# Moving two products of an expert stage to GpSimd and a quarter of its row one-hots to ScalarE

## What was changed

VectorE no longer multiplies the one-hots of b by the low part of the weights: GpSimd does it, in place (`low`). ScalarE copies the sums of the scatter out of PSUM (`copies`), and GpSimd multiplies them with `acts` in SBUF (`products`); the factor 4096 moves into ScalarE's copies of the merged weights and of the result. ScalarE makes one-hots 0 to 7 of the 32 of a, each in two steps, the absolute difference from the digit and then relu(1 - that), between its copies of scores. VectorE makes the digits, the one-hots of b and the high product after six of the eight pairs of searches (`expand`), and at the end of the turn only one-hots 8 to 31. TensorE and ScalarE place two heads of queries ahead of the transposes, two ahead of the merges and four, with the statistics, behind them.

```diff
 LOW = -3.0e38
+MIDDLE = 6
+BY_ACT = 8
...
+near = [sb(f"f_near{n}", [KR, KT * GT], FP16) for n in range(2)]
+digit = sb("f_digit", [KR, BY_ACT + 1])
...
         def scatter(g):
+            pe.wait_ge(S_["wlow"], g + 1)
+            pe.wait_ge(S_["hot"], BY_ACT * (g + 1))
...
-                    pe.wait_ge(S_["prod"], 2 * G * g + 2 * G + 1)
+                    pe.wait_ge(S_["copied"], 2 * G * g + 1)
...
             if more:
-                queries(g + 2)
+                queries(g + 2, range(0, 2))
             transposes(g)
             if more:
-                statistics(g + 2)
+                queries(g + 2, range(2, 4))
             merges(g)
             if more:
-                deviations(g + 2)
+                queries(g + 2, range(4, H))
+                statistics(g + 2)
             inner(g)
             if more:
+                deviations(g + 2)
                 scores(g + 2)
             scatter(g)
             final(g)
...
+        def distance(g, a):
+            if a == 0:
+                act.wait_ge(S_["digit"], BY_ACT + 1)
+                hold(act, S_["ostep"], (3 + EB) * g + 3)
+            if a >= 2:
+                hold(act, S_["hot"], BY_ACT * g + a - 1)
+            s_.activation(near[a % 2][:], ea[:], ACT.Abs, bias=digit[:, a:a + 1]).then_inc(S_["near"], 1)
+        def onehot(g, a):
+            hold(act, S_["near"], BY_ACT * g + a + 1)
+            s_.activation(oa[:, :, a, :], near[a % 2][:].rearrange("p (m g) -> p m g", g=QUAD), ACT.Relu,
+                          bias=digit[:, BY_ACT:BY_ACT + 1], scale=-1.0).then_inc(S_["hot"], 1)
+        def onehots(g, between=None):
+            for m in range(U // 2):
+                if between:
+                    between(m)
+                if 1 <= m <= BY_ACT:
+                    onehot(g, m - 1)
+                if m < BY_ACT:
+                    distance(g, m)
+            for a in range(U // 2 - 1, BY_ACT):
+                onehot(g, a)
+        def scores(g, along=None):
+            def evict(at):
+                n = at % 2
+                act.wait_ge(S_["z_mm"], H * g + H + at + 1)
+                act.wait_ge(S_["z_free"], H * g + at + 1)
+                s_.activation(z[:, 2 * at:2 * at + 2, :].rearrange("p u c -> p (u c)"), ps_z[n][:], ACT.Copy).then_inc(S_["z_out"], 1)
+            if along is None:
+                for at in range(U // 2):
+                    evict(at)
+            else:
+                onehots(along, evict)
         def results(g):
             for t in range(G):
                 act.wait_ge(S_["fin"], G * g + t + 1)
                 act.wait_ge(S_["resd"], G * g + t + 1)
-                s_.activation(res[:, t, :], ps_b[1 + t][:, 0:D], ACT.Copy).then_inc(S_["res"], 1)
+                s_.activation(res[:, t, :], ps_b[1 + t][:, 0:D], ACT.Copy, scale=1.0 / WSCALE).then_inc(S_["res"], 1)
+        def copies(g):
+            act.wait_ge(S_["fin"], G * g)
+            for q in range(2 * G):
+                t, n = q // 2, q % 2
+                act.wait_ge(S_["sct"], 2 * G * g + q + 1)
+                s_.activation(hh[:, t, :, n * (P // 2):(n + 1) * (P // 2)],
+                              ps_b[q % 3][:].rearrange("p (b n) -> p b n", b=EB), ACT.Copy).then_inc(S_["copied"], 1)
...
             act.wait_ge(S_["mrg"], g + 1)
-            s_.activation(wh[:], ps_b[0][0:KR, :], ACT.Copy).then_inc(S_["whd"], 1)
+            act.wait_ge(S_["wlow"], g)
+            s_.activation(wh[:], ps_b[0][0:KR, :], ACT.Copy, scale=WSCALE).then_inc(S_["whd"], 1)
...
         def turn(g):
-            queries(g + 2)
+            queries(g + 2, range(0, 2))
             transposed(g)
+            queries(g + 2, range(2, 4))
+            merged(g)
+            queries(g + 2, range(4, H))
             statistics(g + 2)
-            merged(g)
+            inner(g)
             deviations(g + 2)
-            inner(g)
-            scores(g + 2)
+            scores(g + 2, g)
             weights(g + 1)
+            copies(g)
             results(g)
...
             inner(g)
+            onehots(g)
             if g == NGRP - 2:
                 weights(g + 1)
+            copies(g)
...
-        def onehots(g):
-            lk = chain(dve, S_["ostep"], 4 + EB, g)
+        def expand(g):
+            lk = chain(dve, S_["ostep"], 3 + EB, g)
             dve.wait_ge(S_["whd"], g + 1)
             dve.wait_ge(S_["eud"], g + 1)
+            dve.wait_ge(S_["sct"], 2 * G * g)
             lk(v.tensor_scalar(eb[:], eu[:], EB - 1, None, ALU.bitwise_and), wait=False)
             lk(v.tensor_scalar(ea[:], eu[:], 3, None, ALU.logical_shift_right), wait=False)
-            lk(v.tensor_tensor(wl[:], ps_b[0][0:KR, :], wh[:], ALU.subtract))
+            lk(v.scalar_tensor_tensor(wl[:], ps_b[0][0:KR, :], WSCALE, wh[:], ALU.mult, ALU.subtract))
             for b in range(EB):
                 lk(v.tensor_scalar(ob[:, b, :], eb[:], float(b), None, ALU.is_equal), wait=b == EB - 1)
-            lk(v.tensor_tensor(wob[0][:], ob[:], wh[:].unsqueeze(1).to_broadcast([KR, EB, KT * GT]), ALU.mult))
-            v.tensor_tensor(ob[:], ob[:], wl[:].unsqueeze(1).to_broadcast([KR, EB, KT * GT]), ALU.mult)
-            for a in range(EA):
+            v.tensor_tensor(wob[0][:], ob[:], wh[:].unsqueeze(1).to_broadcast([KR, EB, KT * GT]), ALU.mult).then_inc(S_["ones0"], 1)
+        def onehots(g):
+            for a in range(BY_ACT, EA):
                 last = v.tensor_scalar(oa[:, :, a, :], ea[:].rearrange("p (m g) -> p m g", g=QUAD), float(a), None, ALU.is_equal)
             last.then_inc(S_["oh"], 1)
-        HALF_G = P // QUAD // 2
-        def products(g):
-            dve.wait_ge(S_["gelu"], QUAD * (4 * g + 4) + 2 * QUAD)
-            for q in range(2 * G):
-                t, n = q // 2, q % 2
-                dve.wait_ge(S_["sct"], 2 * G * g + q + 1)
-                at = t * (P // QUAD) + n * HALF_G
-                v.scalar_tensor_tensor(hh[:, t, :, n * (P // 2):(n + 1) * (P // 2)],
-                                       ps_b[q % 3][:].rearrange("p (b n) -> p b n", b=EB), 1.0 / WSCALE,
-                                       k.acts[:, :, at:at + HALF_G].rearrange("p b m g -> p b (m g)"),
-                                       ALU.mult, ALU.mult).then_inc(S_["prod"], 1)
         v.nop().then_inc(S_["z_free"], H)
+        for a in range(BY_ACT):
+            v.memset(digit[:, a:a + 1], -float(a)).then_inc(S_["digit"], 1)
+        v.memset(digit[:, BY_ACT:], 1.0).then_inc(S_["digit"], 1)
...
-        def turn(g, first=False, more=True):
+        def turn(g, more=True):
             topk(g + 1, range(0, 1))
             totals(g, 0)
-            if not first:
-                products(g - 1)
             totals(g, 1)
-            topk(g + 1, range(1, 2))
-            totals(g, 2)
-            topk(g + 1, range(2, U // 2))
+            topk(g + 1, range(1, MIDDLE))
+            expand(g)
+            topk(g + 1, range(MIDDLE, U // 2))
             for t in range(G):
                 select(g + 1, t)
             hold(dve, S_["esum"], G * (g + 2))
             if more:
                 invert(g + 2)
             onehots(g)
-        turn(0, first=True)
+        turn(0)
         with dve.Fori(0, (NGRP - 3) // 2) as i:
             for s in range(2):
                 turn(2 * i + 1 + s)
         turn(NGRP - 2, more=False)
         totals(NGRP - 1, 0)
-        products(NGRP - 2)
         totals(NGRP - 1, 1)
-        totals(NGRP - 1, 2)
+        expand(NGRP - 1)
         onehots(NGRP - 1)
-        products(NGRP - 1)
...
+        def lows(g):
             for n in range(2):
                 hs = slice(n * H // 2, (n + 1) * H // 2)
                 hold(pool, S_["q_out"], 3 * (H * g + (n + 1) * H // 2) + 6)
                 g_.tensor_tensor(ql[:, hs, :], qT[:, hs, :], qh[:, hs, :], ALU.subtract).then_inc(S_["qls"], 1)
+        def prepare(g):
...
+        def keepers(g):
+            g_.tensor_scalar(kept[:], cr2[:], LOW / 2, None, ALU.is_lt).then_inc(S_["wgtd"], 1)
         def normalise(g):
-            pool.wait_ge(S_["expd"], 2 * (g + 1))
-            hold(pool, S_["mstep"], 3 * (g + 1))
-            g_.tensor_scalar(kept[:], cr2[:], LOW / 2, None, ALU.is_lt).then_inc(S_["wgtd"], 1)
-            g_.tensor_tensor(wgt[:], wgt[:], bc(zsum[:], PAIRS), ALU.mult).then_inc(S_["wgtd"], 1)
             hold(pool, S_["wgtd"], 2 * g + 1)
             g_.tensor_tensor(em[:], kept[:], ecand[:], ALU.mult).then_inc(S_["masked"], 1)
+            pool.wait_ge(S_["expd"], 2 * (g + 1))
+            hold(pool, S_["mstep"], 2 * (g + 1))
+            g_.tensor_tensor(wgt[:], wgt[:], bc(zsum[:], PAIRS), ALU.mult).then_inc(S_["wgtd"], 1)
             hold(pool, S_["wgtd"], 2 * g + 2)
             hold(pool, S_["masked"], 2 * g + 1)
             g_.tensor_tensor(wm[:], kept[:], wgt[:], ALU.mult).then_inc(S_["masked"], 1)
+        HALF_G = P // QUAD // 2
+        def products(g):
+            pool.wait_ge(S_["gelu"], QUAD * (4 * g + 4) + 2 * QUAD)
+            for q in range(2 * G):
```

(46 more changed lines are left out.)

## The program it belongs to

```python
q = (hidden_states @ Wq.T + bq).reshape(b, s, H, QD)          # H = 8 heads, QD = 128
# layer norm of q over QD, then two halves, each normalised
s0 = einsum('bshq,eq->bshe', l2norm(q0), l2norm(keys0))       # 128 scores
s1 = einsum('bshq,eq->bshe', l2norm(q1), l2norm(keys1))       # 128 scores
sc0, ix0 = top_k(s0, 16)
sc1, ix1 = top_k(s1, 16)
cs = (sc0[..., :, None] + sc1[..., None, :]).reshape(b, s, H, 256)
ci = (ix0[..., :, None] + ix1[..., None, :]).reshape(b, s, H, 256)
fs, pos = top_k(cs, 16)
fi = take_along_axis(ci, pos, axis=-1)                         # sums of indices: 0 to 254
w = softmax(fs, axis=-1)
inner = einsum('bsd,bshkd->bshk', hidden_states, expert_down[fi])
act = gelu(inner)
out = einsum('bshk,bshko->bso', act * w, expert_up[fi])
x = x + out
```

## Baseline

| what | before |
|---|---|
| median of 3 runs | 1676.88 us (1676.68 to 1679.66) |
| the profiled execution, its own time | 1679.18 us |
| its span in the trace | 1677.4 us |
| VectorE (DVE) busy | 1462.0 us, 87% of the span |
| TensorE (PE) busy | 1269.2 us, 76% |
| ScalarE (ACT) busy | 896.9 us, 53% |
| GpSimd (POOL) busy | 401.4 us, 24% |
| VectorE's share of the chain that ended last | 38% |

### Its profile

One profiled execution on the slowest core, in us unless ns is written; L12 is line 12 of the kernel. 1 busy time (PEld: TensorE's weight loads), 2 busy tenths in 40 slices (PEclk: granted clock), 3 DMA queues, 4 the chain that ended last, 5 costly groups with the idle time before them and its releaser, 6 DMA issues.

```text
span 1677.4 us, 51427 instructions
## 1 busy us (share of the span) xinstructions
PE 1269.2 (76%) x19515; PEld 1047.7 (62%) x19515; DVE 1462.0 (87%) x6158; ACT 896.9 (53%) x1363; POOL 401.4 (24%) x776
## 2 busy tenths in 40 slices
PE   3856799999999993148886796686886866967645
PEld 2543799999999993014455574474565654755544
DVE  5574699999999995883999999999999999999953
ACT  2664899898888971333453353452633633534201
POOL 0010000000000005201453362352432633623330
PEclk9966899999999997555677787787877977877767
DMA  7999221212121204101000000000000000000000
GB/s 185 159 209 237 85 86 45 86 45 86 45 87 45 87 3 138 38 25 34 2 2 14 2 14 9 8 15 3 14 14 2 15 15 2 15 14 2 14 13 7
DMA packets 36354, 80.60 MB, mean 48 GB/s; under 512 B 7514, under 2 KB 26509, under 8 KB 35980
## 3 DMA queue, kind: packets, MB, share of 16 engines
q1 hardware_dynamic: 27544, 53.27, 9.0%
q0 software_dynamic: 3744, 22.14, 6.9%
q10 hardware_dynamic: 4820, 1.85, 0.5%
HBM read 85.22 MB, written 13.95 MB: 59 GB/s over the span
## 4 chain that ended last, share of the span: by engine, by line
DVE 38%; PE 7%; issue 5%; ACT 2%; POOL 1%; DVEq 0%; POOLq 0%; DMA 0%; ACTq 0%
DVE f_idx L1433 5%; DVE f_oa L1484 5%; DVE f_zr L1422 4%; DVE f_idx L1428 4%; DVE f_top L1426 3%; DVE f_top L1418 3%; PE f_psb L1255 3%; DVE f_cr L1453 2%; DVE f_cr L1457 2%; PE f_psb L1245 2%; DVE f_wob L1481 2%; DVE f_ob L1482 2%; DVE f_best L1451 1%; DVE f_ob L1480 1%; PE f_pss L1164 1%
## 5 line engine op out<-in xcount | busy, mean ns | idle before, releaser
L528 ACT ACTIVATE g_amask<-yT,g_nv 128x1664 fp8e4<-128x1664 f32 x256 | 407.4, 1670 | 49.9 <-PE g_acc L606 40.8
L1245 PE MATMUL f_psb<-f_wob,f_oa 92*128 92x32 f16 x1664 | 92.6, 188 | 168.3 <-DVE f_oa L1484 160.4
L606 PE MATMUL g_acc<-g_xo,g_amask 128*128 128x132 f16 (+1 forms) x3584 | 216.3, 216 | 2.8 <-DVE g_amask L577 2.8
L606 PEld LDWEIGHTS g_acc<-g_xo,g_amask 128*128 128x128 fp8e4 x3584 | 203.7, 96 | 3.1 <-DVE g_amask L577 3.0
L1245 PEld LDWEIGHTS f_psb<-f_wob,f_oa 92*128 92x128 f16 x1664 | 90.0, 104 | 172.1 <-DVE f_oa L1484 163.0
L606 PE MATMUL g_acc<-g_xo,adjT 128*128 128x66 f16 x4576 | 168.3, 193 | 7.9 <-DMA g_nv<-negv 7.9
L561 DVE TENSOR_SCALAR g_dmask<-yT,g_nv 128x1664 fp8e4<-128x1664 f32 x160 | 166.1, 1080 | 0.0
L606 PEld LDWEIGHTS g_acc<-g_xo,adjT 128*128 128x128 fp8e4 x4576 | 151.3, 97 | 8.6 <-DMA g_nv<-negv 8.6
L577 DVE SCALAR_TENSOR_TENSOR g_amask<-g_amask,adjT 128x832 uint32<-128x832 uint32 x128 | 130.4, 1019 | 12.1 <-ACT g_amask L528 12.0
L606 PE MATMUL g_acc<-g_xo,g_dmask 128*128 128x132 f16 (+1 forms) x2176 | 134.9, 206 | 0.0
L606 PEld LDWEIGHTS g_acc<-g_xo,g_dmask 128*128 128x128 fp8e4 x2176 | 127.2, 96 | 0.0
(11 more groups left out here) (258 smaller groups left out, 3164.8 us busy)
## 6 DMA issues: line engine op xcount, KB each, us to landing
yT<-in_adj POOLq DMA_DIRECT2D x25, 831.8 KB, 11.0
g_xo<-scratch_x SPq DMA_DIRECT2D x16, 858.0 KB, 6.0
yT<-scratch_u SPq DMA_DIRECT2D x16, 832.0 KB, 4.5
f_x<-scratch_x SPq DMA_DIRECT2D x26, 128.0 KB, 2.1
out<-f_x SPq DMA_DIRECT2D x25, 128.0 KB, 1.7
scratch_x<-wqT SPq DMA_DIRECT2D x6, 429.0 KB, 12.4
p_xs<-in_x SPq DMA_DIRECT2D x3, 768.0 KB, 8.1
r_xs<-in_x SPq DMA_DIRECT2D x3, 768.0 KB, 7.4
```

Source lines behind the costliest of these rows:

```text
L528: ins = s_.activation(buf[n][:, c, :], ub[s], ACT.Sign, bias=nv[s][:, UNIT * j + c:UNIT * j + c + 1], scale=-1.0, saturate=False)
L606: return t_.matmul(acc[s][:, b, at:at + cols], weights, moving, start=first, stop=False, skip_group_check=True)
L1245: last = t_.matmul(bank[:].rearrange("p (b m g) -> p b m g", b=EB, g=QUAD)[:, :, m, :], oa[:, at // QUAD].rearrange("p a g -> p (a g)"), w ...
```

## Timing with the edit

The edit saved 2.8% of the run time.

| | before | after |
|---|---|---|
| median | 1678.27 us (1676.68 to 1680.49, 4 runs) | 1631.45 us (1626.33 to 1635.94, 4 runs) |
| ratio, 95% interval | | 0.9719 (0.9687 to 0.9752) |
| the profiled execution | 1679.18 us, span 1677.4 | 1626.33 us, span 1624.1 |

A forecast was written before the change was run, and what follows sets the result against it. The path from scatter over digits to ScalarE's one-hots was taken to bound the turn at about 61.5 us, 3.6 us less than 65.1; 12 turns give about 43 us, so 1634 us, 8 times in 10 between 1602 and 1664.

The forecast's parts named there:

- VectorE's saving of 7.4 us a turn: Low product (2.29 us), eight one-hots (1.65), four products (2.7), a wait (0.8) leave VectorE, which alone would turn in 57.7.
- The second circle as the longer one: From scatter over digits to ScalarE's one-hots and the next scatter: this path outlasts VectorE's work, making the turn about 61.5 us.
- The sizes along that circle: Digits 29 us after scatter starts, GELUs until 18 us, eight 1.6 us rounds, next scatter 32 to 33 us after digits.
- GpSimd has room: On GpSimd the low product of 4096 columns takes an estimated 8.5 us and ends as the GELUs end.
- the way to slower that hung on it: Low product on GpSimd takes twice the estimate, delaying scores and second sums: turn 66.5 us, 1694 us; slower had chance 0.09.
- Head and tail: The time outside the 12 turns, at the kernel's start and end, should stay within 3 us.

## Review

### Why the prediction came out right, and where its reason did not

The forecast was 1634 us (1602 to 1664); measured were 1631.45 us. The main cause is that VectorE, which had set the turn with almost no idle time, was relieved: it was busy for 63.2 us of a turn of 64.97 before and for 58.3 us of 60.73 after, and its share of the chain that ended last fell from 38% to 17%. What each part gave is less certain. With the four activation products alone put back on VectorE, and everything else of the change kept, the kernel took 1676.96 us, as before the change (ratio 0.9998, 0.9987 to 1.0009). But that is more than the price of the products: with the rest kept, VectorE then waits for the scatter, the scatter for ScalarE's one-hots, and these stand behind GpSimd's low product, which waits for VectorE, so that all of it is one circle of 65 us; and TensorE's granted clock was 0.71 in each of that kernel's ten turns from 893 to 1547 us, against 0.72 to 0.84 after the change, and its share in the loss is not shown. With the eight one-hots alone put back it took 1643.63 us. With the low product alone it took 1635.8 us, which is not clear of the noise (its ratio to before lies in 0.9732 to 0.9779, that of the whole change in 0.9687 to 0.9752). The three losses, 45.5, 12.2 and 4.4 us, add up to more than the 46.8 us gained: each part is worth what it is only with the others in place.

- **VectorE's saving of 7.4 us a turn.** The removed work was read rightly, but the forecast that VectorE alone would then turn in 57.7 us was wrong. A turn of the kernel after takes 60.73 us (64.97 before) and VectorE is busy or blocked in nearly all of it. GpSimd's new order and load came back to VectorE in two ways. The second subtraction of GpSimd, 2.1 us, now runs while VectorE expands the digits, and the two exclude each other: the eight one-hots of b took 385 ns each on average instead of 283, the high product 2.60 us instead of 2.29, together 1.1 us a turn. And the low product on GpSimd delays the sums that VectorE's second selection needs, a wait of 1.3 us a turn. With 0.4 us of waits for the exponentials that is 2.8 of the 3.2 us that are missing; the last 0.4 us was not traced.
- **The second circle as the longer one.** This is the step that failed. The prediction let the circle from the scatter over the digits to ScalarE's one-hots set the turn at 61.5 us. Without six of ScalarE's eight absolute differences the kernel took 1629.04 us, the same within the intervals, so that circle is not the only limit. Without GpSimd's colliding subtraction VectorE's operations ran undisturbed and the kernel still took 1630.63 us, because VectorE then waited 20.0 us instead of 4.9 us in all for ScalarE's exponentials; so VectorE's own round isn't the only limit either. With both left out it took 1614.9 us. Two circles of nearly the same length on average, about 60.5 us each, hold the turn, and either takes over when the other is shortened. The second has not one length, as the prediction had it, but goes with TensorE's granted clock: in the kernel without the subtraction, two turns one after the other took 63.5 us at 0.72 and 59.4 us at 0.84 from scatter to scatter.
- **The sizes along that circle.** The digits were forecast 29 us after the scatter starts and came after 24.7 us; from them to the next scatter 32 to 33 us were forecast and 36 us measured in the turn shown (35 to 37 in the six turns at a granted clock of 0.81 or more, 38 to 39.5 in the four at 0.72). That these errors cancelled is luck. A round of one score copy and two one-hot steps took 1.70 us in the turn shown, where 1.6 us was forecast, and 2.15 us where the scores ran at 0.51. And the rounds began 22 us after the digits and not 18: the low product ended with the GELUs, as forecast, but GpSimd's small operations for the factors, 4.0 us, come behind it, and the sum had no term for them; ScalarE waited 1.45 us for them (the timeline at 1060.91 us). One more table load a turn was left out, too: with the square root of the factors placed behind the GELUs, ScalarE loads its table once more, 1.28 us (at 1058.18 us); in this turn it ended before the factors came and cost nothing.
- **GpSimd has room.** The low product took 7.95 us (8.5 us estimated), and the way to slower that hung on it, twice that time, did not come. But room on an engine is not the same as room at that place in its order: the 7.95 us stood ahead of the factors and sums that VectorE needed next. With the product back on VectorE the wait for the second sums shrank from 15.7 to 0.8 us in all; that is why moving the 2.29 us bought only some 4 us, if anything, instead of 27 us (12 times 2.29 us).
- **Head and tail.** 12 turns of 4.24 us are 50.9 of the 53.3 us between the two profiled spans, so head and tail moved by 2.4 us; within 3 us had been forecast.

### What to carry to other kernels

When work moves off the engine that sets the pace, look for what the new engine has to do next at that place and who waits for it, and whether the two engines can run side by side at all; here these two took back some 2.4 of 7.4 us. Look also at what waits come with the work: four products of 0.69 us, put back, tied VectorE's round to the scatter and cost 45.5 us (what part of it is the lower clock's is not shown), while one product of 2.29 us that waits for nothing cost some 4 us. And when shortening one suspected limit changes nothing, shorten two together before calling either harmless. A price found by putting one part back holds for that order of work alone.

### What the runs showed of the hardware

GpSimd and VectorE blocked each other for whole instructions, and either could be the loser. A GpSimd subtraction of 2.13 us made VectorE's eight one-hots (uint16 to fp16) take 3.63 us instead of 1.70 in one turn and its fp16 product of two SBUF tiles 4.03 instead of 2.29 in another; in a third the subtraction came second and took 3.81 us. In the run without that subtraction all these stretches were gone (283 ns and 2.29 us in every turn). This is as the Trainium skill has it on the page "SBUF — State Buffer", section "Who interferes with whom": the loser stands until the other's instruction is done. The trace agrees with it, also where the page says that a VectorE instruction with one SBUF input, outside the two-port modes, isn't touched: beside GpSimd's low product of 7.94 us the searches, which read one tile each, ran at 4.7 us a pair, as in the kernel before.

What GpSimd needs more than VectorE depends on the operation: 7.95 us against 2.29 us (3.5 times) for the fp16 product of 4096 columns, 1.27 us against 0.685 us (1.9 times) for an fp32 product of 512 columns, which VectorE read out of PSUM and GpSimd in SBUF. The Trainium skill, page "GPSIMD Engine Reference", section "4.1 Engine selection", has about two times for operations with two inputs; the second pair agrees, for the first the measurement decides.

TensorE's granted clock was not the same in every turn. In the run without the subtraction, two turns one after the other, each from the start of a scatter to the start of the next (the view by stretches: us, then busy us of TensorE, its weight loads, VectorE, ScalarE and GpSimd with their instructions, the granted clock, DMA):

```profile
1013.04:1076.54 63.50, 55.64 (x558) 39.49 (x558) 60.19 (x410) 41.57 (x86) 38.18 (x60) 0.72 0.04 10
1076.54:1135.91 59.37, 48.93 (x558) 37.85 (x559) 55.18 (x373) 40.78 (x86) 37.83 (x59) 0.84 0.04 11
```

These are means over a turn, a mix of its two levels, 1.2 and 2.4 GHz. TensorE was busy for 88% of the first stretch and 82% of the second, 6.7 us longer for the same number of matmuls. VectorE's longest waits for the exponentials, 3.4 to 4.0 us, come at the end of the turns at 0.72 (3.60 us at 1078.25 us). In this run and in the kernel after, turns at 0.72 and at 0.81 or more follow each other; with the products back on VectorE each of ten turns had 0.71, with all one-hots back 0.72. What makes the clock alternate or stay low was not tried.
